# Own half of the tokens scanned first from a zero state, prefix's state added as one extra pass per block

## The edit

The loads of the own tokens come first, by chunk. TensorE makes the x part of the own gate, both hidden products and the modulations, the context part of the own gate, and only then the prefix's gate (`prefix_gate`), in banks that the own gate has left. The own scans start from 0.0. The prefix's sigmoids and products are spread over the loop of the scans. Its state is summed after them; its product with `Wtemp` (`s_rows`, eight passes) gives one row per trace, and a further pass in each block of the temporal gate adds that row times the powers of alpha (`temp_last`). Eight blocks get such a pass. The low parts of `Wsoma` and `Wtemp` are made by chunk, that of `Wout` after `t_lo_ex`. In the output product's first half the order is by block instead of by chunk.

```diff
+H1_BANK = (4, 6)
+MOD_BANK = (4, 5, 6, 7)
+MODS = (0, 1, 3, 2)
+MOD_PRE_BANK = 0
+PRE_ORDER = (1, 0, 2, 3)
+STATE_BANK = MOD_BANK[D - 1]
+CARRY_BANK = ROW_BANK = PRE_ORDER[-1]
...
+    s_rows, u_rows = xp_hi[:, :, SUMS_AT:SUMS_AT + P], xp_hi[:, :, ROWS_AT:ROWS_AT + P]
+    decay_rows = xp_lo[:, :, ROWS_AT:ROWS_AT + P]
...
+        sp.dma_start(labels[:, :], d["labels"]).then_inc(labels_loaded, 16)
+        for k in range(K):
+            sp.dma_start(x[:, k, OWN], d["xo"][:, k, :]).then_inc(xo_loaded[k], 16)
+            sp.dma_start(raw_of(WGX)[:, k, :], d["wg"][0][:, k, :]).then_inc(wgx_loaded[k], 16)
+        sp.dma_start(wn1, d["wn1"].rearrange("p k h -> p (k h)")).then_inc(wn1_loaded, 16)
         for k in range(K):
             sp.dma_start(x_prefix[:, k, 0:NT], d["xp"][:, k, :]).then_inc(xp_loaded[k], 16)
-            sp.dma_start(raw_of(WGX)[:, k, :], d["wg"][0][:, k, :]).then_inc(wgx_loaded[k], 16)
-        sp.dma_start(wn1, d["wn1"].rearrange("p k h -> p (k h)")).then_inc(wn1_loaded, 16)
         load(RAW_AT[WGC])
-        sp.dma_start(x[:, :, OWN], d["xo"]).then_inc(xo_loaded, 16)
-        sp.dma_start(labels[:, :], d["labels"]).then_inc(labels_loaded, 16)
+        sp.dma_start(identity[:, :], d["identity"]).then_inc(identity_loaded, 16)
+        load(RAW_AT[SOMA])
+        load(RAW_AT[TEMP])
+        sp.wait_ge(co_lo_done, K)
+        sp.wait_ge(edge_context, 1)
         sp.dma_start(gated_prefix[:, :, 0:E], d["xt"]).then_inc(tokens_loaded, 16)
-        sp.dma_start(identity[:, :], d["identity"]).then_inc(identity_loaded, 16)
-        for r in range(RAW_AT[SOMA], RAW_AT[wi_tile(0)]):
-            load(r)
-
-        for r in range(RAW_AT[wi_tile(0)], len(RAW)):
+        for r in range(RAW_AT[OUT], len(RAW)):
...
+        sigmoid_wg(3)
+        t_part(0)
+        prefix_sigmoid(0)
         weight_hi(TEMP)
-
+        prefix_sigmoid(1)
...
+        pool.wait_ge(t_lo_ex, 1)
         weight_lo(OUT)
...
+        context_lo(0)
+        context_lo(1)
+        h1_part(0)
+        context_lo(2)
+        context_lo(3)
...
+        def sum_rows():
+
+            own = start_state[:].unsqueeze(2)
+            spread = s_rows.rearrange("p k (g c) -> p k g c", c=SQUARE)
+            chain(dve.tensor_copy(spread[:, :, 0:BANDS - 1, 0:D], own.to_broadcast([P, K, BANDS - 1, D])))
+            settled()
+            dve.tensor_tensor(spread[:, :, 0, D:RANK_ROWS], start_state[:], f(spread[:, :, 0, 0:D]), ALU.subtract).then_inc(sums_done, 1)
+
+        def decay_powers():
+
+            dve.wait_ge(same_row_done, 1)
+            chain(dve.tensor_tensor(row_alphas[:, :], same_row[:, 0:D], same_row[:, D:RANK_ROWS], ALU.add))
+            settled()
+            chain(dve.tensor_tensor(row_alphas[:, :], row_alphas[:, :], alpha[:, 1:1 + D], ALU.mult))
+            settled()
+            chain(dve.tensor_reduce(row_alpha[:, :], row_alphas[:, :], AX_X, ALU.add))
+            settled()
+            dve.tensor_tensor_scan(decays, row_alpha[:, 0:1].to_broadcast([P, NT]), no_bias[:, 0:1].to_broadcast([P, NT]), 1.0,
+                                   ALU.mult, ALU.add).then_inc(decays_done, 1)
+
+        def rows_lo():
+
+            dve.wait_ge(decays_hi_done, 1)
+            dve.tensor_tensor(decay_rows[HI_LO], decays[HI_LO].rearrange("p (b n) -> p b n", b=K), f(decay_rows[HI_LO]), ALU.subtract)\
+               .then_inc(decays_lo_done, 1)
+            dve.wait_ge(rows_hi_done, 1)
+            dve.tensor_tensor(u_rows[LO_HI], psum[LO_HI, ROW_BANK, :].rearrange("p (j n) -> p j n", j=K), f(u_rows[LO_HI]), ALU.subtract)\
+               .then_inc(rows_lo_done, 1)
...
                 ins = dve.tensor_tensor_scan(tr[:, n, 0:NT], decay[:, 1 + n:2 + n].to_broadcast([P, NT]), tr[:, n, 0:NT],
-                                             start_state[:, k, n:n + 1], ALU.mult, ALU.add)
+                                             0.0, ALU.mult, ALU.add)
                 ins.then_inc(scanned, 1)
             dve.wait_ge(scanned, (k + 1) * D)
             dve.tensor_copy(last_state[:, k, :], tr[:, :, LAST]).then_inc(states_read, 1)
+            if k == 0:
+                prefix_modulation()
+            if k == 1:
+                gate_prefix(0)
+                prefix_weights()
+                centre_out()
+            if k == K // 2:
+                gate_prefix(2)
+            if k == K - 1:
+                gate_prefix(3)
...
+        carried_states()
+        settled()
+        sum_rows()
...
+        decay_powers()
...
+        rows_lo()
...
+        pe.wait_ge(xp_lo_done, K)
+        h1_product(1)
+
+        pe.wait_ge(wn2_done, 1)
+        pe.wait_ge(h1_lo_done, 1)
+        for n in MODS:
+            if MOD_BANK[n] == H1_BANK[1]:
+                pe.wait_ge(h1_hi_done, 2)
+            if MOD_BANK[n] == STATE_BANK:
+                pe.wait_ge(co_done, K)
+            three_passes(pe, psum[:, MOD_BANK[n], :], wn2_hi[:, cols_of(n)], wn2_lo[:, cols_of(n)], h1_hi[0], h1_lo[0],
+                         True, True).then_inc(mod_group, 1)
...
+        def own_context(j):
             for k in range(K):
-                if i == 0:
-                    pe.wait_ge(wgc_hi_done, k + 1)
+                if j == 0:
                     pe.wait_ge(wgc_lo_done, k + 1)
+                    pe.wait_ge(co_lo_done, k + 1)
+                last = three_passes(pe, psum[:, j, :], w_c[:, k, cols_of(j)], w_c_lo[:, k, cols_of(j)], co_hi[:, k, PRE], co_lo[:, k, PRE],
+                                    False, k == K - 1)
+            last.then_inc(wg_group, 1)
+
+        for j in range(K):
+            own_context(j)
...
+        def prefix_gate(i):
+            at = psum[:, i, :]
+            pe.wait_ge(sig_done, i + 1)
+            if i == MOD_PRE_BANK:
+                pe.wait_ge(mod_pre_in, 1)
+            pe.matmul(at, ones_rows, bg_parts, start=True, stop=False)
+            for k in range(K):
+                pe.matmul(at, xp_hi[:, k, cols_of(i)], w_x[:, k, :], start=False, stop=False)
+                pe.matmul(at, xp_hi[:, k, cols_of(i)], w_x_lo[:, k, :], start=False, stop=False)
+                pe.matmul(at, xp_lo[:, k, cols_of(i)], w_x[:, k, :], start=False, stop=False)
...
+        for i in PRE_ORDER:
+            prefix_gate(i)
...
+        soma_first(K - 1, lambda k: carry_sums(BLOCKS) if k else None)
+        carry_sums(BLOCKS)
...
+        def temp_last(h, j, before=None):
+
+            if before:
+                before()
+            own = temp_block(h, j)[:, EX:HALF_N[h]] if h == 0 else temp_block(h, j)
+            rows, powers = u_rows[:, j, :], decay_rows[:, h * (K // 2):(h + 1) * (K // 2), :]
+            pe.matmul(own.rearrange("p (b n) -> p b n", b=K // 2), rows, powers, start=False, stop=False)
+            hi, lo = w(TEMP)
+            k = K - 1
+            three_passes(pe, temp_block(h, j), hi[:, k, cols_of(j)], lo[:, k, cols_of(j)], t_hi[:, k, HALF[h]], t_lo[:, k, HALF[h]],
+                         False, True).then_inc(temp_group, 1)
+
+        wait_lo(pe, TEMP)
+        by_chunk(TEMP, 1, t_hi, t_lo, temp_block, range(K), lambda k: pe.wait_ge(t_lo_done, k + 1),
+                 lambda i: pe.wait_ge(soma_done, HALVES_AT[0, i]), temp_group, range(K - 1))
+        pe.wait_ge(sums_done, 1)
+        hi, lo = w(TEMP)
+        for k in range(K):
+            pe.matmul(psum[:, ROW_BANK, :], s_rows[:, k, :], hi[:, k, :], start=(k == 0), stop=False)
+            last = pe.matmul(psum[:, ROW_BANK, :], s_rows[:, k, :], lo[:, k, :], start=False, stop=(k == K - 1))
+        last.then_inc(rows_group, 1)
+        pe.wait_ge(t_lo_ex, 1)
         for j in range(K):
+            if j < 2:
+                pe.wait_ge(soma_done, HALVES_AT[1, 2 * j + 1])
+            elif j == K - 1:
+                pe.wait_ge(rows_lo_done, 1)
+            product(temp_block(0, j), TEMP, parts(t_hi, t_lo, HALF[0]), j, chunks=range(K - 1))
             if j == 0:
-                pe.wait_ge(carry_read, 1)
-            else:
-                pe.wait_ge(sig_done, j + 1)
-            product(block_of(SOMA_BANK, 0, j), SOMA, parts(xo_hi, xo_lo, HALF[0]), j).then_inc(soma_group, 1)
-        second_half(SOMA, SOMA_BANK, xo_hi, xo_lo, lambda i: pe.wait_ge(soma_done, i + 1), soma_group)
-
-
-        def temp(h, chunks, bank_free):
-            by_chunk(TEMP, h, t_hi, t_lo, temp_block, range(K), lambda k: pe.wait_ge(t_lo_done, k + 1), bank_free, temp_group, chunks)
-
-        def soma_read(i):
-            pe.wait_ge(soma_done, (HALVES_AT[0, 2], HALVES_AT[0, 3], HALVES_AT[1, 1], HALVES_AT[1, 3])[i])
-
-        wait_lo(pe, TEMP)
-        pe.wait_ge(scanned, K * D)
-        temp(1, range(K - 1), lambda i: None)
-        pe.wait_ge(t_lo_ex, 1)
-        temp(0, range(K), soma_read)
-        temp(1, (K - 1,), lambda i: None)
+                pe.wait_ge(t_lo_done, K)
+                pe.wait_ge(decays_lo_done, 1)
+                pe.wait_ge(rows_lo_done, 1)
+            temp_last(0, j)
+        for j in range(K):
+            temp_last(1, j)
```

(136 more changed lines are left out.)

403 lines of the change are left out of this document (194 added, 209 removed).

## The program it belongs to

```python
ctx    = causal_ema(x, tau_ctx)                          # h = alpha * h + x_t, over the tokens
wg     = sigmoid(concat([x, ctx]) @ Wg.T + bg)
gated  = x * wg
mod    = 0.5 + sigmoid(gelu(x @ Wn1.T + bn1) @ Wn2.T + bn2)         # one per token and trace, D = 4
traces = [causal_ema(gated * mod[..., d:d+1], tau_raws[d]) for d in range(4)]
temporal = sum(traces[d] * softmax(blend, axis=0)[d] for d in range(4))
gate   = sigmoid(temporal @ Wtemp.T + btemp)
soma   = gelu(x @ Wsoma.T + bsoma)
x      = x + layernorm((soma * gate) @ Wout.T) * gamma + beta
```

## Baseline

| | before |
|---|---|
| median time | 442.63 us |
| profiled execution, its own time | 443.43 us |
| its span, slowest core | 441.6 us |
| spans of the eight cores | 435.7 to 441.6 us |
| TensorE busy in the span | 407.9 us (92%) |
| VectorE busy | 332.5 us (75%) |
| ScalarE busy | 151.5 us (34%) |
| GpSimd busy | 96.4 us (22%) |

### Profiler output for the unedited kernel

How to read it: one execution, slowest core, us unless ns; L and a number is a source line. 1 busy time by engine, 2 the same in 40 slices (tenths; PEclk the granted TensorE clock), 3 DMA queues, 4 the chain that set the end, 5 groups by cost and what they waited for, 6 DMA issues and landing times.

```text
span 441.6 us, 5068 instructions; the slowest of 8 cores (435.7 to 441.6 us)
## 1 busy us (share of the span) xinstructions
PE 407.9 (92%) x1990; PEld 343.5 (78%) x1990; DVE 332.5 (75%) x498; ACT 151.5 (34%) x213; POOL 96.4 (22%) x73
## 2 busy tenths in 40 slices
PE   6975999965679997999999999999999999999997
PEld 5854888865579996788888888888888888888886
DVE  3699948999867989994848583778485845888975
ACT  2554364332466741422222242314040524140400
POOL 1434806668342865000000000000000000010000
PEclk9798799987689999999999999999999999999999
DMA  6991022000310000332222222252222222162002
GB/s 122 292 317 65 8 91 96 1 0 4 133 56 0 1 1 1 138 147 96 96 96 96 95 96 95 95 191 95 96 95 96 96 95 95 30 256 96 0 0 97
DMA packets 8236, 39.52 MB, mean 89 GB/s; under 512 B 1170, under 2 KB 1554, under 8 KB 4116
## 3 DMA queue, kind: packets, MB, share of 16 engines
q1 hardware_dynamic: 6820, 29.74, 20.0%
q0 software_dynamic: 1392, 9.44, 6.0%
HBM read 38.14 MB, written 1.05 MB: 89 GB/s over the span
## 4 chain that ended last, share of the span: by engine, by line
PE 68%; DVE 20%; ACT 3%; DMA 2%; POOL 2%; SPq 2%; issue 2%; DVEq 0%; ACTq 0%
PE psum L161 22%; PE psum L162 21%; PE psum L163 21%; DMA raw<-in_wg 2%; DVE x_prefix L1075 2%; DVE trace L1075 2%; DVE x_prefix L1061 2%; POOL w_lo L717 2%; DVE a_lo L1221 2%; DVE trace L1061 1%; DVE trace L1085 1%; SPq L452 1%; DVE soma L892 1%; DVE ctx_edge L919 1%; DVE last_state L1079 1%
## 5 line engine op out<-in xcount | busy, mean ns | idle before, releaser
L161 PE MATMUL psum<-a_hi,w_hi 128*128 128x512 f32 (+4 forms) x572 | 213.6, 373 | 24.1 <-issue 6.8
L162 PE MATMUL psum<-a_lo,w_hi 128*128 128x512 f32 (+4 forms) x572 | 211.0, 369 | 0.0
L163 PE MATMUL psum<-a_hi,w_lo 128*128 128x512 f32 (+4 forms) x572 | 210.3, 368 | 0.0
L161 PEld LDWEIGHTS psum<-a_hi,w_hi 128*128 128x128 f32 x572 | 111.8, 196 | 43.9 <-issue 7.2
L163 PEld LDWEIGHTS psum<-a_hi,w_lo 128*128 128x128 f32 x572 | 111.7, 195 | 17.7
L162 PEld LDWEIGHTS psum<-a_lo,w_hi 128*128 128x128 f32 x572 | 111.9, 196 | 17.0
L1248 DVE SCALAR_TENSOR_TENSOR a_lo<-psum,a_hi 128x512 fp32r<-128x512 f32 x48 | 32.7, 689 | 59.0 <-ACT a_hi L696 59.0
L696 ACT ACTIVATE a_hi<-psum 128x512 fp32r<-128x512 f32 x48 | 28.3, 597 | 139.1 <-PE psum L163 139.1
L488 ACT ACTIVATE w_hi<-raw 128x2048 fp32r<-128x2048 f32 x27 | 51.5, 1909 | 15.2 <-DMA raw<-in_wi,row_at 7.3
L1253 DVE TENSOR_TENSOR w_lo<-raw,w_hi 128x2048 fp32r<-128x2048 f32 x21 | 47.9, 2282 | 0.0
L734 POOL DMA_INDIRECT raw<-in_wi,row_at x4 | 3.9, 970 | 165.7 <-DVE x_prefix L1262 165.7
(11 more groups left out here) (233 smaller groups left out, 418.5 us busy)
## 6 DMA issues: line engine op xcount, KB each, us to landing
raw<-in_swi SPq DMA_DIRECT2D x8, 1024.0 KB, 4.8
raw<-in_swo SPq DMA_DIRECT2D x8, 1024.0 KB, 4.8
raw<-in_g SPq DMA_DIRECT2D x3, 1024.0 KB, 4.8
x_prefix<-in_xp SPq DMA_DIRECT2D x4, 256.0 KB, 8.7
raw<-in_wg SPq DMA_DIRECT2D x4, 256.0 KB, 8.4
raw<-in_wg SPq DMA_DIRECT2D x1, 1024.0 KB, 12.7
x<-in_xo SPq DMA_DIRECT2D x1, 1024.0 KB, 14.7
trace<-in_xt SPq DMA_DIRECT2D x1, 1024.0 KB, 14.8
```

The source lines that it names most:

```text
L161: pe.matmul(out, w_hi, x_hi, start=start, stop=False)
L162: pe.matmul(out, w_hi, x_lo, start=False, stop=False)
L163: return pe.matmul(out, w_lo, x_hi, start=False, stop=stop)
```

## Expected

VectorE, not TensorE, was taken to bound the first 120 us. The terms 21 - 5 - 4 + 3 = 15 us came off 442.6, giving 427.6; predicted 427.5 us, range 419 to 438.

## Measured

Run time stayed within half a per cent, up by 0.49%.

The changed kernel takes 445.33 us (median of 15 runs; the kernel before 443.40 beside it). The ratio to the kernel before is 1.0049, 95% interval 1.0026 to 1.0072: slower by half a per cent, where 427.5 us was forecast. For the changed kernel that is 440.5 us. For the kernel before it is 438.4 us in the executions measured beside the first four experiments and 437.8 us beside the last two; the changed kernel itself was not run again beside them, so differences to its 440.5 us can hold some tenths of a microsecond that come from the group of runs.

What follows compares the result with a forecast made beforehand.

Steps and rivals of the forecast that it cites:

- What bounds the stage, and the start of the scans: First 120 us: VectorE, not TensorE, binds; with the prefix's gate out of the way the scan loop starts 21 us earlier.
- The length of the scan loop: Scan loop: some 5 us longer from prefix work moved in; perhaps 3 us back as the late addition loses GpSimd work.
- The step that failed: Before the first temporal gate: new decay scan, rows' split and 16 small passes add about 4 us.
- The other side: Early stage: VectorE and GpSimd stall each other, prefix's gate waits, state and row products stay late: 445 us; slower 0.07.
- the forecast 15: Whole kernel: 15 us off the path, summed as 21 - 5 - 4 + 3.

Runs made afterwards that it cites:

- the first four experiments: The changed kernel with GpSimd's subtractions cut to 32 columns (0.9983), 4 of 32 state sums (1.0149), no extra pass (0.9979), all three together (0.9902).
- the last two: All the changed kernel's work in another order (0.9964); that reordered kernel with three temporal blocks instead of one ahead of the wait for the rows (0.9950).

## Review

### Why the prediction was wrong

**What bounds the stage, and the start of the scans.** It said that VectorE, not TensorE, bounds the first 120 us, and that the own scans could start 21 us earlier. VectorE did bound the scans (busy for 9.9 of the 10 us from 60 to 70), and taking the prefix out of their way did start them earlier; but from 96 to 116 us it was TensorE that worked without a gap. The first product of a trace started at 51.93 us instead of 67.97, 16.0 us earlier and not 21. The sum had one block of 12 passes of the gate between the splits and the first sigmoid, and those took 3.1 us, near its 2.8. It left out the 12 passes of the modulations that TensorE makes ahead of that block: they ran from 41.24 to 46.50 us at half clock (0.43 us each), after TensorE had idled for 8.3 us behind the splits on VectorE.

**The length of the scan loop.** It said 5 us longer for the prefix work moved in, and 3 us back because GpSimd's late work goes. From the first product to the last sum the loop took 42.4 us instead of 47.6: 5.2 us shorter and not 2 longer. A copy and an addition of 3.48 and 5.04 us, held by GpSimd before, took 0.17 and 0.68, which is 7.7 us back and not 3. So at the scans' sum the lead was 21.2 us, near the 19 that these terms add up to. That closeness is luck: one term missed by 5 us to the one side and the others by 7 to the other.

**The step that failed.** "The new decay scan, the rows' split and 16 small passes add about 4 us before the first temporal gate." From the scans' sum to the first mix of gate and soma the kernel before needed 9.6 us and the changed one 31.5: the term was 21.9 us, and that is the main cause of the outcome. The lead of 21.2 us was gone at the first mix, which started 0.8 us later than before. The prediction priced the operations (3.7 us of passes). It left out the waits between four engines, and that TensorE had to catch up on passes that it had made ahead of the scans' sum before:

- The sums of the prefix's state can start only when the last of the prefix's products has been gated, at 92.1 us, behind the last scans. Before they ran within the own gate. They are 32 float32 products on TensorE, with 9 passes of the soma product between them, at half clock, and VectorE waited 6.9 us for them. With 4 of the 32, undisturbed cores (mean granted clock 0.945 or more) gained 6.4 us.
- Small VectorE operations of that chain ran beside GpSimd's whole-tile subtractions and took 3.9, 4.6 and 4.9 us. With the last two subtractions cut to 32 columns the same cores gained 4.8 us.
- The extra pass with its splits, its wait of 8.1 us on TensorE and the half clock behind it: without it the same cores gained 6.9 us.
- All three left out gave 422.2 us on such cores (10 spans from three executions), 18.3 below the changed kernel and 16.2 below the kernel before. So most of the scans' lead reached the end once this chain was gone. That is near the forecast 15, in a kernel that no longer does what the forecast priced.
- The 93 passes of the soma and temporal products that TensorE had still to make behind the scans' sum: with all three left out it worked without a wait, and the first mix still came 16.9 us behind the scans' sum (median of the eight cores), 7.4 more than before.

How much of the 18.3 us is waiting and how much is TensorE's added work is only partly known, since those kernels leave out both together. With every operation kept and only the order changed, the undisturbed cores went from 440.5 to 436.1 us, and the chip from 1.0049 to 0.9964 of the kernel before. So about 4 us at least were order and waiting alone; the two orders tried gave no more.

**The other side.** It named a way in which the time could end at 445 us: small operations of VectorE and GpSimd stall each other, the prefix's gate waits behind them, and the chain of row products comes as late as before. The first and the last happened, and the time was 445.33 us. The prefix's gate did not wait behind stalls: TensorE was busy throughout from 60 to 80 us, and what came late was its last product on VectorE, behind the scans. The 445 was not added up from terms, so that it fits to 0.3 us is luck; slower had been given a chance of 0.07. The row that warned was already there, an addition of 5.04 us at 109.82 where the next one of its size took 0.69; the sum booked it as a gain of 3 us from work that moves away, and not as the price of each such operation that the change puts beside the next subtraction.

The page "SBUF — State Buffer" of the Trainium skill, section "Who interferes with whom", says that VectorE instructions with two inputs in SBUF, and those in a mode with two ports, share a port pair with GpSimd and that the later one blocks for the whole instruction. The traces agree: an addition of four columns with both inputs in SBUF took 3.92 us beside a subtraction of GpSimd's, where the operation of the same size behind it took 0.16, while the 16 scans of the loop, with one input in PSUM, took 1.19 to 1.21 us each, also the four from 77.70 to 82.25 us that ran beside GpSimd's subtractions.

### What to carry to other kernels

Taking a long engine chain off the front moves the end only if what hangs on its result also moves. Before booking the lead, walk from the new last input to the first operation that both kernels share, count each change of engine and each earlier instruction in the queues that it passes, and add the clock at which TensorE will meet it. Count too what TensorE made ahead of the old input and will now have to make behind the new one. Treat a VectorE operation that took several times its normal time in the old trace (here 5.04 us instead of 0.69) as a price list: an operation on the critical chain with both inputs in SBUF, placed beside the same GpSimd work, can pay up to that. Delaying the GpSimd work moves the price to the next user: with the subtractions put behind the rows' split, and made by chunk, the first mixes and their splits took 1.5 us each instead of 0.43.

### What the runs showed of the hardware

A pair of cores can run at a granted clock of 0.81 for far longer than an early stall lasts, beside another pair of the same die at full clock. In the kernel without the extra pass, TensorE on core 4 (us, busy, granted clock, DMA share, GB/s):

```profile
core 4 of [0, 1, 2, 3, 4, 5, 6, 7], span 439.4 us
140.00:160.00 20.00, 20.00 (x152) 0.81 0.00 1
...
220.00:240.00 20.00, 20.00 (x89) 1.00 0.30 106
```

and on core 6, of the same die and in the same execution:

```profile
core 6 of [0, 1, 2, 3, 4, 5, 6, 7], span 434.3 us
140.00:160.00 20.00, 20.00 (x171) 1.00 0.00 1
```

Cores 4 and 5 (439.4 and 442.3 us, mean clock 0.91) had such a stretch and cores 6 and 7 (434.3 and 433.8 us, 0.96) had not. It ended at about 210 us under unchanged load. In the profiled execution with all three shares left out it took all four cores of the other die, until about 260 us, and cores 4 and 5 until about 175 us.

Pairs with a mean clock under 0.93 were 11 of 60 in the changed kernel, 18 of 44 and 17 of 40 with narrow subtractions and without the extra pass, and 13 and 15 of 20 with short sums and with all three out; the kernel before, measured beside these four, had 12 of 76. In the two reordered kernels they were 5 and 2 of 40, with none of 76 in the kernel before beside them. So the group of runs matters, and within one group the kernels with work left out have more of them than the kernel before. Why was not tested, so how much of their 5 to 18 us a whole chip would keep is open. The result of the change itself doesn't hang on it: in the 8 runs of it without such a pair the median is 444.9 us. The page "TensorE: Matmul & The Clock Gate" of the Trainium skill, section "Seeing it yourself", tells of a limiter that takes a whole die to 13/16 of the clock under dense matmuls. The level agrees with the 0.81 measured here; the extent doesn't always, since cores 4 and 5 had it without cores 6 and 7.
